# Turning and moving the row maxima of the attention scores for two units of four heads at a time

## The diff under test

The tiles for the maxima hold two units (16 columns) instead of one. `turn_max(W)`, `copy_max(W)` and `shift_row(W)` handle units 2W and 2W + 1 together, so there are 32 of each instead of 64, and each DMA carries 4 KB instead of 2 KB. For W of 1 and more they stand at the heads of the odd units: after the first head of unit U = 2W - 1, for units U + 1 and U + 2; ScalarE issues the DMA behind the Exp of the second head. `scores` waits for the row only at the first head of an even unit. For the first two units there is one turn, after the maxima of both. `max_head` now waits for the turn only where it begins a new pair.

```diff
-        rowmax = sb("rowmax", [P, 2, GH * TT], BF16)
-        rowmax_t = sb("rowmax_t", [GH * TT, 2, P], BF16)
+        rowmax = sb("rowmax", [P, 2, 2 * GH * TT], BF16)
+        rowmax_t = sb("rowmax_t", [2 * GH * TT, 2, P], BF16)
...
-            def turn_max(U):
-                pe.wait_ge(s_max, GH * (U + 1))
-                if U >= 1:
-                    pe.wait_ge(s_ntc, U)
-                nc.tensor.transpose(b_turn[0:GH * TT, 0:P // 2].bitcast(BF16), rowmax[:, U % 2, :], ident_bf[:, :]).then_inc(s_nt, 1)
+            def turn_max(W):
+
+                pe.wait_ge(s_max, 2 * GH * (W + 1))
+                if W >= 1:
+                    pe.wait_ge(s_ntc, W)
+                nc.tensor.transpose(b_turn[0:2 * GH * TT, 0:P // 2].bitcast(BF16), rowmax[:, W % 2, :], ident_bf[:, :]).then_inc(s_nt, 1)
...
-                if i == 0:
-                    pe.wait_ge(s_row[U % 2], 16 * (U // 2 + 1))
+                if i == 0 and U % 2 == 0:
+                    W = U // 2
+                    pe.wait_ge(s_row[W % 2], 16 * (W // 2 + 1))
...
-                turn_max(U)
+            turn_max(0)
...
-                        if i == 1:
-                            turn_max(2)
...
-                    if i == 0 and U >= 1 and U + 2 < UNITS:
-                        turn_max(U + 2)
+                    if i == 0 and U % 2 == 1 and U + 2 < UNITS:
+                        turn_max((U + 1) // 2)
...
-            def shift_row(U):
-
-                g = U % GROUPS
-                act.wait_ge(s_ntc, U + 1)
-                act.dma_start(stack_q[SHIFT_ROW:SHIFT_ROW + 1, U // GROUPS % 2, GH * g:GH * g + GH, :].rearrange("o h (t k) -> o (h t) k", t=TT),
-                              rowmax_t[:, U % 2, :]).then_inc(s_row[U % 2], 16)
+            def shift_row(W):
+
+                n, h = W // 2, 2 * GH * (W % 2)
+                act.wait_ge(s_ntc, W + 1)
+                act.dma_start(stack_q[SHIFT_ROW:SHIFT_ROW + 1, n % 2, h:h + 2 * GH, :].rearrange("o h (t k) -> o (h t) k", t=TT),
+                              rowmax_t[:, W % 2, :]).then_inc(s_row[W % 2], 16)
...
-                    if i == (U == 0) and U + 2 < UNITS:
-                        copy_max(U + 2)
-                    if i == 1 + (U == 0) and U + 2 < UNITS:
-                        shift_row(U + 2)
+                    if U % 2 == 1 and U + 2 < UNITS:
+                        if i == 0:
+                            copy_max((U + 1) // 2)
+                        if i == 1:
+                            shift_row((U + 1) // 2)
...
-                if i == 0 and U >= 2:
-                    dve.wait_ge(s_nt, U - 1)
+                w = GH * TT * (U % 2) + TT * i
+                if i == 0 and U % 2 == 0 and U >= 4:
+                    dve.wait_ge(s_nt, U // 2 - 1)
...
-                                                              ALU.add, ALU.max, rowmax[:, U % 2, TT * i + t:TT * i + t + 1])
+                                                              ALU.add, ALU.max, rowmax[:, U // 2 % 2, w + t:w + t + 1])
```

More of the change, by code:

```diff
@@ L765, in take_v, with copy_max @@
                                      b_seven[:, :].rearrange("p (r d) -> p r d", d=HD), ACT.Copy).then_inc(s_v, 1)
[L767 to L771, removed]
-            def shift_row(U):
-                g = U % GROUPS
-                act.wait_ge(s_ntc, U + 1)
-                act.dma_start(stack_q[SHIFT_ROW:SHIFT_ROW + 1, U // GROUPS % 2, GH * g:GH * g + GH, :].rearrange("o h (t k) -> o (h t) k", t=TT),
-                              rowmax_t[:, U % 2, :]).then_inc(s_row[U % 2], 16)
+            def copy_max(W):
+                act.wait_ge(s_nt, W + 1)
+                if W >= 2:
+                    act.wait_ge(s_row[W % 2], 16 * (W // 2))
+                nc.scalar.activation(rowmax_t[:, W % 2, :], b_turn[0:2 * GH * TT, 0:P // 2].bitcast(BF16), ACT.Copy).then_inc(s_ntc, 1)
+            def shift_row(W):
[3 more added lines that the diff above has]
+                              rowmax_t[:, W % 2, :]).then_inc(s_row[W % 2], 16)
             def apply_norm(norm, n, src, dst):
@@ L814, in _ @@
             take_v(1)
-            for U in range(2):
-                copy_max(U)
-                shift_row(U)
+            copy_max(0)
+            shift_row(0)
             for c in range(NB):
@@ L1087, in max_head @@
                         last = nc.vector.tensor_tensor_reduce(junk_max[:, TT * (i % 2) + t, :], b_max[i % 2][:, t * SEQ:(t + 1) * SEQ], bias_all[:, b * TT + t, :], 1.0, -3.0e38,
-                                                              ALU.add, ALU.max, rowmax[:, U % 2, TT * i + t:TT * i + t + 1])
+                                                              ALU.add, ALU.max, rowmax[:, U // 2 % 2, w + t:w + t + 1])
                 else:
-                    last = nc.vector.tensor_reduce(rowmax[:, U % 2, TT * i:TT * i + TT], b_max[i % 2][:, :].rearrange("p (t k) -> p t k", t=TT),
+                    last = nc.vector.tensor_reduce(rowmax[:, U // 2 % 2, w:w + TT], b_max[i % 2][:, :].rearrange("p (t k) -> p t k", t=TT),
                                                    AX.X, ALU.max)
```

## The computation

```python
def _L0_xattn_ref(Q, K, V, ...):          # Q = layernorm(x), K = V = ctx
    q, k, v = ...                          # n, 16 heads, 256, 16
    attn = jnp.einsum('nhqd,nhkd->nhqk', q, k) / jnp.sqrt(D)
    attn = jnp.where(padding_mask..., attn, neg_inf)
    attn = jnp.where(attention_mask..., attn, neg_inf)
    p = jax.nn.softmax(attn, axis=-1)      # takes the maximum of each row off first
    out = jnp.einsum('nhqk,nhkd->nhqd', p, v)
    return jnp.einsum('nle,fe->nlf', out.reshape(n, lq, e), Wo) + bo

def _L0_ffn_ref(src, ...):
    ...                                    # q, k, v with biases
    scores = jnp.einsum('bqhd,bkhd->bhqk', q, k) * scale
    probs = jax.nn.softmax(scores, axis=-1)
    ...                                    # Wo, layer norm
    expert_idx = jnp.remainder(jnp.floor(keys).astype(jnp.int32), 4)
    ...                                    # relu(x @ W1[e] + b1[e]) @ W2[e] + b2[e]
    return _layer_norm(x + ff_out, ln2_g, ln2_b)
```

## Baseline

| what | us |
|---|---|
| time, median of 3 runs (lowest, highest) | 634.89 (634.27, 638.56) |
| the profiled execution's own time | 635.66 |
| its span | 633.9 |
| TensorE matmuls busy (share of the span) | 548.4 (87%) |
| VectorE busy | 407.9 (64%) |
| ScalarE busy | 251.1 (40%) |
| GpSimd busy | 271.8 (43%) |
| ScalarE's DMA queue (q10): 64 moves of maxima | 1024 packets, 0.13 MB, 0.2% of 16 engines |

### One profiled run, no edit

The page is one execution under the profiler, slowest core; times in us unless marked ns, Lnnn a source line. Parts: engine busy times, 40 slices in busy tenths (PEclk is TensorE's granted clock), DMA queues, the critical chain, the costliest instruction groups (busy, mean ns, idle before and its releaser), DMA issues.

```text
span 633.9 us, 12580 instructions
## 1 busy us (share of the span) xinstructions
PE 548.4 (87%) x3938; PEld 372.5 (59%) x3939; DVE 407.9 (64%) x1284; ACT 251.1 (40%) x506; POOL 271.8 (43%) x338
## 2 busy tenths in 40 slices
PE   7858899999999999999999997862189999999990
PEld 4525677676676676576676664432047776666670
DVE  6364677758868867866867758756615555555562
ACT  1203555555655665665565565550011111111110
POOL 6202341532544444544444443132025666666652
PEclk8958899999999999999999999995579999999996
DMA  4555565635565665554554346370011211112110
GB/s 149 125 137 137 152 169 150 209 94 145 149 148 142 163 155 145 152 144 137 143 149 132 108 109 170 106 284 34 5 36 50 63 52 55 35 49 58 60 50 15
DMA packets 60482, 72.39 MB, mean 114 GB/s; under 512 B 9480, under 2 KB 50828, under 8 KB 60176
## 3 DMA queue, kind: packets, MB, share of 16 engines
q1 hardware_dynamic: 55760, 63.22, 35.9%
q0 software_dynamic: 3648, 8.40, 4.4%
q10 hardware_dynamic: 1024, 0.13, 0.2%
HBM read 53.90 MB, written 19.27 MB: 115 GB/s over the span
## 4 chain that ended last, share of the span: by engine, by line
PE 57%; DVE 15%; issue 9%; DMA 9%; POOL 5%; SPq 3%; ACT 1%; POOLq 0%; DVEq 0%; ACTq 0%
PE bank L696 9%; PE bank L714 8%; PE bank L425 7%; PE bank L563 7%; PE bank L431 6%; PE bank L545 5%; PE bank L525 5%; PE bank L549 3%; DVE junk_max L1087 3%; DMA q_parts<-parts 2%; DMA w<-in_x 2%; PE bank L705 2%; DMA k_parts<-parts 2%; DVE rowmax L1090 2%; SPq L315 2%
## 5 line engine op out<-in xcount | busy, mean ns | idle before, releaser
L825 ACT ACTIVATE probs<-bank 128x512 f32<-128x512 f32 x256 | 150.7, 596 | 137.6 <-PE bank L549 87.9
L1087 DVE CUSTOM_DVE_ANT_0 junk_max<-bank,bias_all 128x256 bf16<-128x256 f32 x256 | 96.0, 419 | 62.4 <-PE bank L525 61.9
L545 PE MATMUL bank<-stack 97*128 97x256 bf16 x512 | 115.3, 278 | 3.4 <-DMA stack<-rowmax_t 2.1
L1090 DVE TENSOR_REDUCE rowmax<-bank 128x2 bf16<-128x512 f32 x128 | 85.9, 685 | 47.6 <-PE bank L525 46.7
L525 PE MATMUL bank<-stack 96*128 96x256 bf16 x512 | 100.8, 281 | 10.9 <-DMA stack<-q_parts 7.3
L696 PE MATMUL bank<-w,o_t 128*128 x152 | 71.8, 616 | 0.8 <-ACT o_t L852 0.6
L425 PE MATMUL bank<-w,w_attn 128*128 128x256 f32 x256 | 70.8, 403 | 0.9 <-ACT w L742 0.5
L563 PE MATMUL bank<-probs,v_ones 128*32 128x256 f32 x1024 | 69.2, 388 | 2.0 <-ACT probs L825 2.0
L714 PE MATMUL bank<-w,stack 128*128 x304 | 68.8, 380 | 0.4 <-ACT stack L857 0.4
L872 POOL TENSOR_TENSOR rstd_output<-var_eps_output,neg_half 128x2 f32<-128x2 f32 x35 | 25.1, 717 | 102.3 <-DVE var_eps_output L1051 101.7
L852 ACT ACTIVATE o_t<-bank 128x256 f32<-128x256 f32 x19 | 7.3, 384 | 152.7 <-PE bank L688 152.7
(11 more groups left out here) (151 smaller groups left out, 781.2 us busy)
## 6 DMA issues: line engine op xcount, KB each, us to landing
w<-in_w SPq DMA_DIRECT2D x16, 512.0 KB, 8.2
k_parts<-parts SPq DMA_DIRECT2D x16, 384.0 KB, 4.2
stack<-k_parts SPq DMA_DIRECT2D x32, 192.0 KB
q_parts<-parts SPq DMA_DIRECT2D x16, 384.0 KB, 3.2
stack<-q_parts SPq DMA_DIRECT2D x32, 192.0 KB
stack<-k_parts SPq DMA_DIRECT2D x32, 128.0 KB
stack<-q_parts SPq DMA_DIRECT2D x32, 128.0 KB
w<-in_ctx SPq DMA_DIRECT2D x8, 256.0 KB, 5.8
```

Of the source, the lines that this page charges most:

```text
L545: last = mm(dst, stack_k[0:SHIFT_ROW + 1, n % 2, h, k * P:(k + 1) * P], stack_q[0:SHIFT_ROW + 1, n % 2, h, :], start=True, stop=(a == 1))
L825: nc.scalar.activation(probs[:, U % 2, i, :], b_score[i % 2][:, :], ACT.Exp).then_inc(s_exp, 1)
L1087: last = nc.vector.tensor_tensor_reduce(junk_max[:, TT * (i % 2) + t, :], b_max[i % 2][:, t * SEQ:(t + 1) * SEQ], bias_all[:, b * TT + t, ...
L1090: last = nc.vector.tensor_reduce(rowmax[:, U % 2, TT * i:TT * i + TT], b_max[i % 2][:, :].rearrange("p (t k) -> p t k", t=TT), AX.X, ALU.max)
```

## Expected

The prediction took TensorE to bound the attention stage. It took about 9 us of gain off 634.9 us and added 10 us for stalls and start, giving 636; it predicted 635.5 us, range 626 to 647 us.

## On the chip

Slower: a run takes 5.2% more time than it did.

| | before | after |
|---|---|---|
| time, median of 4 runs each (lowest, highest) | 636.72 us (634.27, 642.79) | 670.79 us (666.48, 674.55) |
| ratio to before, 95% interval | | 1.052 (1.042 to 1.062) |
| the profiled execution's own time; its span | 635.66; 633.9 us | 674.55; 672.8 us |
| TensorE's waits for the row of maxima, in the profile | 2.1 us in 1 wait | 40.4 us in 23 waits |

The change made the kernel 5.2% slower. The profiled execution of the changed kernel is the slowest of its four.

A forecast was written before the change was run, and what follows sets the result against it.

The forecast's parts named there:

- TensorE bounds the attention stage: In the attention stage TensorE is busy nearly throughout, and whatever it is spared shortens the end almost one for one.
- The even unit's row has less than a unit between issue and use: Row of maxima for a block's third unit: lead falls from almost two units to 2.9 us, issue 209.23, scores 212.10.
- The row takes 4 to 4.5 us beside a weight load: Guessed DMA time of a row; about half of 15 such places would stall TensorE some 1.5 us each, 12 us.
- Its reason: The row's DMA runs beside the weight load issued at 205.64, which lands after some 8 us.
- In sum: 634.9 - 9 + 10 = 636: Whole kernel: 634.9 us less the 9 us gain plus 10 us lost, so no change within 1%, chance 0.43.
- Gain of about 9 us: On TensorE in the attention stage: 5 us from 32 turns fewer and 4 us from fewer waits for maxima.
- The start costs 0.5 to 1 us: At the kernel's first scores, which now wait for the second unit's maxima as well: another 0.5 to 1 us.
- The strongest way to the other side: Rows moving in under 2.9 us beside other traffic: no stall, 626 us; faster by over 1% had chance 0.27.

## Looking back

### Why the prediction was wrong

The measured outcome: the changed kernel takes 670.8 us where the one before takes 636.7, ratio 1.052 (1.042 to 1.062), and the forecast was no change, 635.5 us within 626 to 647. The main cause, shown: TensorE waits 40.4 us, in 23 waits, for the DMA that moves the row maxima beside q; before it waited 2.1 us. With that wait put off by seven heads and the row left out of the scores, the merged kernel took 634.6 us (ratio 0.994). With the turn moved as in the change but nothing merged it took 672.7 us, as slow as the changed kernel. With the loads of q into the stack cut, the waits were 8.8 us in place of 40.4.

- *TensorE bounds the attention stage, and what it is spared or made to wait shortens or lengthens the end almost one for one*: right. With the row's DMA issued one Exp earlier the waits fell by 13.7 us and the time by 11.4.
- *The even unit's row has less than a unit between issue and use, 2.9 us in the block shown*: the mechanism was right, and so was the figure for that place. After the change TensorE was ready for the third unit 3.0 us after the issue in the second unit of the block shown, and 4.45 us after that in the fourth unit of the block ahead of it. Over all blocks the medians of this lead are 3.2 and 4.3 us.
- *The row takes 4 to 4.5 us beside a weight load; about half of the 15 such places stall 1.5 us each, 12 us; the others hardly*: this is the step that failed. The median was 4.9 us from issue to landing over all rows, and those waited for came into use 5.25 us after the issue in the median. That exceeds the lead in most second units, and also in most fourth units, which the prediction left out of the sum. So there were 23 waits of 1.76 us, one of them at the start, in place of about 8 of 1.5: 40.4 us where the prediction had 12.
- Its reason failed too. Weight loads were taken as what delays the row. With only the loads of q into the stack cut, the row landed in 2.5 us in the median, no wait of the four that stayed fell in the 200 us in which the experts' W2 is loaded, the weight load that the prediction meant, and the five rows issued within 5 us behind such a load landed after 1.6 to 3.1 us. With only the loads of k cut, the median stayed at 4.8 us. In the changed kernel thirteen of the sixteen parts of a row landed within 2.0 us in the median, and the last three at 3.3, 4.7 and 4.9 us; three is also the number of copies that the largest load of q writes, as a broadcast. That these loads hold a few DMA engines fits this and is not shown. The loads of q run in every block, and 14 of the 15 blocks behind the first had a stall. The 5.7 us that the trace of before showed for the one row waited for was nearer the truth than the guess that replaced it, and the landing events of that trace have 4.8 us as the median of all 64 rows.
- "In sum: 634.9 - 9 + 10 = 636": the terms do not add up to that. Stalls of 12 us and 0.5 to 1 us at the start are 12.5 to 13 us, which gives 638.4 to 638.9 us. That is still within the range and 32 us short of what was measured.
- *Gain of about 9 us*: too large. With the wait out of the way the merging gave 4.1 us (1.7 to 6.5). The waits at the turns did halve, 16.4 to 7.2 us over the span. One profile of that kernel shows TensorE waiting 21.8 us for loads of q where it was 7.3 before, which would take such a gain back; that is one run and not settled.
- Not in the sum at all: TensorE also ran slower. In the attention stage the mean granted clock went from 0.98 to 0.94, between the levels of 2.4 and 1.2 GHz, and TensorE was busy 359.4 us instead of 354.4 though it had 32 turns fewer. That its stops are the reason is not shown; with the wait for the row taken out the clock was 0.96.
- *The start costs 0.5 to 1 us*: wrong, and of no weight. The first scores began 0.7 us earlier. The row came in with a load of masks under way in both kernels, though it was issued 2.5 us later after the change.
- *The strongest way to the other side, a row that moves in under 2.9 us, gives 626 us*: with the loads of q cut the row landed in 2.5 us and the kernel took 630.0 us in one execution. The forecast named the right condition, and the traffic of the kernel does not meet it.

The Trainium skill, "DMA: Bandwidth & Descriptors", Rules for kernel authors, advises to coalesce many small transfers into a large one. This case agrees in that a move of 2 KB took as long as one of 4 KB (5.24 and 5.25 us at the same place of a block). What counted for the time of the kernel was when it was issued.

### What to carry to other kernels

Before a transfer is batched or moved, write down for every place of use the time from its issue to the moment the reader is ready, and compare it with a landing time measured under the traffic of that place: a 4 KB transfer took 2.0 us with the loads into the stack cut and 4.9 us beside them, and leads of mostly 3.0 to 4.5 us lay just between. A wait that is absent from a trace says only that the lead was long enough, not how long the transfer takes: before the change one row of 64 was waited for, and they took 4.8 us in the median. Where the trace shows one landing, use it rather than a kinder guess, and count all places. If pairs are to be merged, the earlier member would keep its lead if what feeds it ran a unit further ahead too; no run tried that.

### What the runs showed of the hardware

- Equal bytes, unequal neighbours: cutting the loads of q shortened a 4 KB move on another queue from 4.9 to 2.5 us, cutting the loads of k from 4.9 to 4.8, at DMA shares of 0.41 and 0.39. How much a transfer is delayed could not be read from the DMA share.
- A small transfer can wait for a few of its parts: a 4 KB move is reported as landed in sixteen parts, of which thirteen came within 2.0 us in the median and the last three at 3.3, 4.7 and 4.9 us, beside loads that broadcast one block two and three times. With these loads cut all but the last came within 1.9 us, and the last at 2.5.
- A row issued at 36.53 us came into use at 42.19, one issued at 39.01 at 41.51: both within half a microsecond after a load of masks that was under way, 5.7 and 2.5 us after their own issues. An issue 2.5 us later cost nothing there.
